# Mixture-of-kernels convolutions on one core: a new order for the first images

## The chip, the cores and the metric

One Trainium2 chip, one core. The metric is the time of the program on the device in microseconds (us). A run of the profiler gives in addition one execution with every instruction's time, counted from the start of the span.

## The reference

```python
x = x + L0(gn(x))      # x: 16 images x 32 channels x 96 x 96, f32; gn: each channel of an image to mean 0, variance 1

def L0(x):             # per image b
    gate = softmax(mean(x, (-2, -1)) @ gate_w.T + gate_b)       # 7 experts
    kw1  = einsum('be,eoihw->boihw', gate, experts_w1) + conv1_w   # 32 x 32 x 3 x 3, one set per image
    kb1  = gate @ experts_b1 + conv1_b
    kw2, kb2 = the same with w2, b2
    out1 = relu(conv3x3_same(x, kw1) + kb1)
    return x + conv3x3_same(out1, kw2) + kb2
```

## The kernel before, in words

An image lies on 128 partitions as 4 groups of rows times 32 channels: row 4k+g stands in group g as row k of 24. A 3x3 convolution then needs products with the partitions as they are (STRAIGHT) and with the two halves of 64 partitions exchanged (CROSSED). Both the image and the kernels are split into a high and a low f16 part (HI, LO), and three of the four products are made: `PRODUCTS = ((HI, HI), (HI, LO), (LO, HI))`, image part first. One convolution is 5 groups of output rows (`g`, one PSUM bank `pg[g]` each), and a group is 3 products x 3 column shifts x 2 sides = 18 matmuls of 128x64 weights on up to 480 columns (L375). Images are numbered 0 to 15.

**Steps of one image**, by engine:
- SyncE (SP) issues all transfers: `load` of the image (8 of 144 KB for images 0 and 1, 4 of 288 KB for the others), `cross1` (a1 to c1, the exchange of halves for the first convolution, 2 transfers), `store` (8).
- VectorE (DVE): `statistics` (6 bn_stats, L600), `aggregate` (L605 to L607), `channel_moments` (L615 to L618), `softmax_in` and `softmax_out` (L624 to L635), `mixture` for expert 0 to 6 (L645: `mix` = gate x kernels + mix, both convolutions in one instruction of 386 elements), `biases`, `weights` (L662: the low part of the weights; L665: two copies that exchange halves), `hidden_low` for each group (L672), `clear_rim` (L679), `finish` for each group (L688).
- TensorE (PE): `gather_rows` (L358, sums over the partition groups for the statistics), `logits` (L366), `conv1_group`, `conv2_group` (L375).
- ScalarE (ACT): `normalise` (L490, `xh`), `high_part` (L495, `a1` HI), `exponentials` (L509), `weights_high` (L518), `hidden` for each group (L533, two instructions), `cross2` (L549, two copies for the second convolution).
- GpSimd (POOL): `coefficients` (L839 to L849: 1/sqrt, bias, gate products), `low_part` (L858: `a1` LO = xh - HI, four instructions), `residual_bias` (L866), `residual` (L872).

Every engine runs its own list in the order in which it is written, and waits on semaphores, so an instruction that waits holds up everything written behind it on its engine. In the regular part each engine has a function `slot(s)` with the steps of several images around s; a loop of two laps over six slots and some slots written out before and behind it call it. On VectorE a slot holds `hidden_low` of image s, the mixture of image s+1, `finish` of image s-1 and the statistics of image s+2; on TensorE conv1 of s and conv2 of s-1.

**The beginning** is written out by hand. The expert kernels (14 sets and the two fixed ones) are loaded by ScalarE's queue, padded on VectorE (`pad_kernels(0)`, `(1)`, L702), transposed on TensorE (`transpose_kernels(0..7)`, L338, through banks pg0 to pg3) and copied to `bank` by ScalarE (even n, L479) and VectorE (odd n, L730). Only then does VectorE take the statistics of image 0, then those of image 1, and mix both convolutions of image 0, then of image 1. TensorE warms up with 7 dummy matmuls (L348), does the HI products of the first convolution of image 0 in all groups, then its LO products, then conv1 of image 1 group by group with `gather_rows(2)` behind group 0. Its slot(1) begins with `gather_rows(3)`, conv1 group 4 of image 1, and then conv2 of image 0. VectorE's slot(1) begins with `hidden_low(1, 0)`, behind which stands `aggregate(3)`.

Of the kernel before, what the change touches and what calls it, by code (L numbers as in the profile page):

```python
# [49 lines left out]
WARM = 7  # L50
# [40 lines left out]
def build(nc, x, w1, b1, w2, b2, ew1, eb1, ew2, eb2, gw, gb, out):  # L91
# [18 lines left out]
    with ctx:  # L110
# [51 lines left out]
        crossed1_high = [sem(f"crossed1_high{i}") for i in range(EARLY)]  # L162
# [61 lines left out]

        def run(step, s, offset, first, *args):


            t = s.plus(offset)
            if not isinstance(t.i, int):
                assert t.c >= first and t.c + (LAPS - 1) * RING < N  # L230
                step(t, *args)
            elif first <= t.number < N:
                step(t, *args)

        def schedule(slot, eng, begin, first, last, link=None, per_slot=0):
# [14 lines left out]
            for s in range(first + RING * LAPS, last + 1):  # L250
                slot(Sample(0, s))

# [4 lines left out]
        def _(sp):  # L257
# [32 lines left out]
            def cross1(t):  # L290


                if early(t):
                    parts = ((hi1_ok, HI, LO, crossed1_high[t.ring]), (lo1_ok, LO, 2, crossed1[t.ring]))
                else:
                    parts = ((lo1_ok, HI, 2, crossed1[t.ring]),)
                for ready, p0, p1, done in parts:
                    sp.wait_ge(ready, t.number + 1)
                    for half, d0 in ((0, 0), (1, 1)):
                        sp.dma_start(halves(c1[t.parity])[half][:, p0:p1, d0:d0 + NB, :].rearrange("p a b w -> p a (b w)"),  # L300
                                     halves(a1[t.parity])[half][:, p0:p1].rearrange("p a b w -> p a (b w)")
                                     ).then_inc(done, 16)

            load(Sample(0, 0))

            def slot(s):
                run(load, s, 2, 1)
                run(cross1, s, 0, 0)
# [10 lines left out]
        def _(pe):  # L319
# [8 lines left out]
            def transpose_kernels(n):  # L328
# [4 lines left out]
                if n >= 4:  # L333

                    pe.wait_ge(wt_act if n % 2 == 0 else wt_dve, (n - 4) // 2 + 1)
                for j in range(3):
                    kw, row = divmod(part * 3 + j, 2)
                    last = nc.tensor.transpose(  # L338
                        pg[n % 4][:, j * P:(j + 1) * P],
# [4 lines left out]
            def warm_up():  # L344

                pe.wait_ge(whi_ok, 1)
                for _ in range(WARM):
                    nc.tensor.matmul(pset[:, P:2 * P], ident[:, :], same[:, :], start=True, stop=True)  # L348
# [20 lines left out]
            def products(v, s, g, pairs, *sides):  # L369
                for image, weight in pairs:  # L370
                    if early(s) and v == 0 and g == 0 and image == LO:
                        wait_low_part(s)
# [16 lines left out]
            def conv1_group(s, g):  # L389
                if g == 0:  # L390

                    pe.wait_ge(w_ok, s.number + 1)
                    if early(s):
                        pe.wait_ge(crossed1_high[s.ring], 32)
                    else:
                        wait_low_part(s)

                if s.at_least(2):
                    pe.wait_ge(fin_ok, (s.number - 2) * GRP + g + 1)
                else:  # L400
                    pe.wait_ge(hid_ok, g + 1)
                products(0, s, g, PRODUCTS, *conv1_sides(s, g)).then_inc(conv1_ps, 1)

            def first_conv1():

                s = Sample(0, 0)
                pe.wait_ge(w_ok, 1)
                pe.wait_ge(crossed1_high[0], 32)
                pe.wait_ge(wt_act, 4)
                pe.wait_ge(wt_dve, 4)  # L410
                for g in range(GRP):
                    products(0, s, g, PRODUCTS[:2], *conv1_sides(s, g))
                for g in range(GRP):
                    products(0, s, g, PRODUCTS[2:], *conv1_sides(s, g)).then_inc(conv1_ps, 1)

            def conv2_group(s, g):
                if g == 0:
# [3 lines left out]
                    pe.wait_ge(rim_ok, 2 * (s.number + 1))  # L421

# [10 lines left out]
            for n in range(8):  # L433
# [15 lines left out]
            def slot(s):  # L449
# [5 lines left out]
                run(conv1_group, s, 0, 1, 4)  # L455
# [11 lines left out]
        def _(act):  # L467
# [8 lines left out]
            def copy_kernels(n):  # L476
# [4 lines left out]
                              pg[n % 4][:, 0:3 * P].rearrange("p (j e o) -> p e j o", j=3, e=4),  # L481
                              WS).then_inc(wt_act, 1)

            def normalise(t):

                c = col[t.ring]
                act.wait_ge(coef_ok, t.number + 1)
                if t.at_least(2):
                    act.wait_ge(lo1_ok, t.number - 1)
                nc.scalar.activation(xh[t.parity][:, :, :], img[t.ring][:, :, :], ACT.Identity,  # L490
                                     bias=c[:, NBIAS:NBIAS + 1], scale=c[:, RSTD:RSTD + 1]).then_inc(xh_ok, 1)
# [6 lines left out]
            def high_part(t):  # L498
                act.wait_ge(coef_ok, t.number + 1)
                if t.at_least(2):  # L500
                    act.wait_ge(conv1_ps, (t.number - 1) * GRP)
                else:
                    act.wait_ge(pads_ok, 1)
                high_rows(t, 0, NB).then_inc(hi1_ok, 1)
# [7 lines left out]

            def weights_high(t):
                act.wait_ge(mix_ok, t.number + 1)
# [40 lines left out]
            for n in range(0, 8, 2):  # L555
                copy_kernels(n)
            act.wait_ge(coef_ok, 1)
            act.wait_ge(pads_ok, 1)
            high_rows(Sample(0, 0), 0, NB // 2)
            exponentials(Sample(0, 0))  # L560
            high_rows(Sample(0, 0), NB // 2, NB).then_inc(hi1_ok, 1)
# [350 lines left out]
```

## Time and profile before

| | |
|---|---|
| median of 3 runs | 372.83 us (371.85 to 376.41) |
| profiled execution, its own time | 373.65 us |
| its span | 371.8 us |
| PE busy | 320.5 us (86%) |
| DVE busy | 301.0 us (81%) |
| ACT, POOL busy | 252.6 us (68%), 199.6 us (54%) |
| mean granted TensorE clock | 0.97 of full speed |

Busy time is that of an engine's own instructions, without the waits. A chain of waits is followed back from the last instruction; the timeline of an engine gives each instruction's start, length, and behind it in brackets the idle time before it with what ended it.

### The profile page before, as it was taken

The page shows a single profiled execution, that of the slowest core. Times are in us where ns is not written, and L with a number is a line of the kernel's source. Part 1 is how long each engine was busy: PE and PEld are TensorE (multiplying, and loading weights), DVE is VectorE, ACT ScalarE, POOL GpSimd, SP SyncE. Part 2 cuts the span into 40 slices and gives each one's busy share as a digit, 9 for nine tenths or more (in the row PEclk, how much of TensorE's full clock was granted, in tenths as well). Part 3 has the DMA queues.
Part 4 walks back from the last instruction along what each step waited for, and adds up shares of the span by engine and source line. Part 5 has one row for each costly group of instructions (what it writes and reads, how often), then busy time and mean ns, then how long its engine had stood idle before and what let it go on. Part 6 is the DMA issues. An engine that isn't in the chain of part 4 may idle for free.

```text
span 371.8 us, 8541 instructions
## 1 busy us (share of the span) xinstructions
PE 320.5 (86%) x2983; PEld 198.4 (53%) x2983; DVE 301.0 (81%) x679; ACT 252.6 (68%) x278; POOL 199.6 (54%) x236
## 2 busy tenths in 40 slices
PE   2328773599999997999997999989999999999994
PEld 2216532356465754565554557555556555676552
DVE  3699945699979998899988799998999898796432
ACT  1155229877877887797877578887778787866720
POOL 8039417492928484666648084847576674933000
PEclk9999968599999999999999899999999999999999
DMA  9942990607989596949795795969697967194055
GB/s 194 219 74 56 229 189 2 130 3 189 198 191 194 136 234 151 219 116 220 168 203 127 175 194 150 220 150 230 147 203 165 213 148 178 42 216 112 18 130 127
DMA packets 107148, 58.19 MB, mean 157 GB/s; under 512 B 102497, under 2 KB 103009, under 8 KB 107105
## 3 DMA queue, kind: packets, MB, share of 16 engines
q1 hardware_dynamic: 106304, 57.03, 72.3%
q10 hardware_dynamic: 608, 0.59, 0.6%
q8 instruction: 26, 0.43, 0.5%
q14 instruction: 18, 0.14, 0.1%
q0 software_dynamic: 192, 0.01, 0.0%
HBM read 19.47 MB, written 18.87 MB: 103 GB/s over the span
## 4 chain that ended last, share of the span: by engine, by line
PE 38%; DVE 26%; DMA 11%; issue 9%; SPq 9%; ACT 3%; POOL 2%; ACTq 0%; DVEq 0%; POOLq 0%
PE pg L375 36%; DMA c<-a 10%; DVE mix L645 6%; DVE a L672 5%; DVE img L688 4%; SPq L273 4%; SPq L287 3%; DVE wts L662 3%; DVE stats L600 2%; SPq L300 2%; PE pg L338 2%; POOL a L858 1%; DMA natural<-in_L_conv_conv_w 1%; PE pstat L358 1%; DVE wts L665 1%
## 5 line engine op out<-in xcount | busy, mean ns | idle before, releaser
L375 PE MATMUL pg<-a,wts 128*64 128x480 f16 (+1 forms) x1440 | 295.2, 364 | 15.1 <-DMA c<-a 9.2
L375 PE MATMUL pg<-c,wts 128*64 128x480 f16 (+1 forms) x1440 | 300.7, 369 | 0.0
L375 PEld LDWEIGHTS pg<-c,wts 128*64 128x64 f16 x1440 | 155.3, 110 | 72.6 <-issue 1.1
L375 PEld LDWEIGHTS pg<-a,wts 128*64 128x64 f16 x1440 | 155.8, 110 | 52.1 <-issue 15.3
L858 POOL TENSOR_TENSOR a<-xh,a 128x576 f16<-128x576 f32 x64 | 85.3, 1364 | 12.9 <-POOL col L866 8.5
L533 ACT ACTIVATE hid<-pg,col 128x480 f32<-128x480 f32 x80 | 52.4, 656 | 40.8 <-PE pg L375 26.1
L549 ACT COPY c<-a 64x2352 f32<-64x2352 f32 x32 | 68.9, 2153 | 16.3 <-DVE a L672 13.2
L645 DVE SCALAR_TENSOR_TENSOR mix<-bank,gate,mix 128x386 f32<-128x386 f32 x96 | 74.0, 771 | 2.4
L839 POOL TENSOR_TENSOR col<-col,minus_half 128x1 f32<-128x1 f32 x16 | 13.5, 845 | 113.6 <-DVE col L618 113.6
L672 DVE TENSOR_TENSOR a<-hid,a 128x480 f16<-128x480 f32 x80 | 55.5, 695 | 20.8 <-ACT a L533 19.1
L872 POOL TENSOR_SCALAR img<-img,col 128x1152 f32<-128x1152 f32 x32 | 58.4, 1834 | 0.1
L688 DVE SCALAR_TENSOR_TENSOR img<-pg,img 128x480 f32<-128x480 f32 (+1 forms) x80 | 47.1, 631 | 12.7 <-PE pg L375 10.2
L533 ACT ACTIVATE a<-pg,col 128x480 f16<-128x480 f32 x80 | 52.6, 657 | 0.0
L600 DVE BATCH_NORM_STATS2 stats<-img 128x6 f32<-128x384 f32 x96 | 45.6, 544 | 0.1
L490 ACT ACTIVATE xh<-img,col 128x2304 f32<-128x2304 f32 x16 | 36.9, 2306 | 10.0 <-POOL col L840 10.0
L495 ACT ACTIVATE a<-img,col 128x2304 f16<-128x2304 f32 (+1 forms) x17 | 37.3, 2194 | 6.5 <-POOL col L840 6.5
L662 DVE TENSOR_TENSOR wts<-mix,wts 128x384 f16<-128x384 f32 x16 | 20.6, 1290 | 0.3 <-ACT wts L518 0.3
L358 PE MATMUL pstat<-triples,same 128*128 128x12 f32 x32 | 6.9, 290 | 15.4 <-DVE triples L607 15.4
L518 ACT CAST wts<-mix 128x384 f16<-128x384 f32 x16 | 8.2, 512 | 16.0 <-DVE mix L645 16.0
L358 PEld LDWEIGHTS pstat<-triples,same 128*128 128x128 f32 x32 | 5.4, 211 | 21.4 <-DVE triples L607 16.0
L665 DVE COPY wts<-wts 64x768 f16<-64x768 f16 x32 | 13.2, 414 | 0.8
L615 DVE COPY col<-pstat 128x1 f32<-128x1 f32 x16 | 2.5, 157 | 13.3 <-PE pstat L358 13.0
(61 smaller groups left out, 146.0 us busy)
## 6 DMA issues: line engine op xcount, KB each, us to landing
c<-a SPq DMA_DIRECT2D x28, 588.0 KB, 8.7
img<-in_x SPq DMA_DIRECT2D x56, 288.0 KB, 5.6
out<-img SPq DMA_DIRECT2D x60, 180.0 KB, 3.0
out<-img SPq DMA_DIRECT2D x60, 108.0 KB, 2.4
c<-a SPq DMA_DIRECT2D x8, 294.0 KB, 5.3
img<-in_x SPq DMA_DIRECT2D x16, 144.0 KB, 5.0
out<-img SPq DMA_DIRECT2D x4, 120.0 KB, 2.1
out<-img SPq DMA_DIRECT2D x8, 60.0 KB, 1.8
```

Of the source, the lines that this page charges most:

```text
L375: last = nc.tensor.matmul(pg[g][side * 64:side * 64 + 64, at:at + nb * W].rearrange("p (b w) -> p b w", w=W), wts[s.c % WSETS][kind][:, v, ...
L490: nc.scalar.activation(xh[t.parity][:, :, :], img[t.ring][:, :, :], ACT.Identity, bias=c[:, NBIAS:NBIAS + 1], scale=c[:, RSTD:RSTD + 1]).t ...
L495: return nc.scalar.activation(a1[t.parity][:, HI, b0:b1, 1:1 + W], img[t.ring][:, b0:b1, :], ACT.Identity, bias=c[:, NBIAS:NBIAS + 1], sca ...
L533: last = nc.scalar.activation(o, pg[g][:, 0:SPG * W].rearrange("p (b w) -> p b w", w=W), ACT.Relu, bias=c[:, B1:B1 + 1], scale=HS / WS)
L549: last = nc.scalar.copy(d, a[:, :, first:first + NB * RP // 2])
L600: last = nc.vector.bn_stats(stats[t.ring][:, j, :], flat[:, j * SC:(j + 1) * SC])
L645: nc.vector.scalar_tensor_tensor(out=mix[:, (e + 1) % 2, :, :], in0=bank[:, e, :, :], scalar=gate[t.ring][:, e:e + 1], in1=bank[:, E, :, : ...
L662: link(nc.vector.tensor_tensor(st[:, :, LO, :], mix[:, E % 2, :, 0:TAPS], st[:, :, HI, :], ALU.subtract))
L672: nc.vector.tensor_tensor(a2[s.parity][:, LO, j0:j1, 1:1 + W], hid[g_parity(s, g)][:, :, :], a2[s.parity][:, HI, j0:j1, 1:1 + W], ALU.subt ...
L688: nc.vector.scalar_tensor_tensor(out=r, in0=pg[g][:, 0:(b1 - b0) * W].rearrange("p (b w) -> p b w", w=W), scalar=1.0 / (WS * HS), in1=r, o ...
L858: last = nc.gpsimd.tensor_tensor(a1[t.parity][:, LO, b0:b1, 1:1 + W], xh[t.parity][:, b0:b1, :], a1[t.parity][:, HI, b0:b1, 1:1 + W], ALU. ...
L872: last = nc.gpsimd.tensor_scalar(img[t.ring][:, b0:b1, :], img[t.ring][:, b0:b1, :], c[:, RS1:RS1 + 1], c[:, RB:RB + 1], ALU.mult, ALU.add)
```

## The change

The kernel's regular slots stay. What is written ahead of them is replaced:

- **Statistics between the kernel steps.** VectorE takes the two halves of image 0's statistics (`statistics_first(0)`, `(1)`) before and behind `pad_kernels(0)`, and its moments between the copies of the first kernels; the kernels of the second convolution come behind.
- **One convolution at a time.** For images 0 and 1 `mixture_early`, `weights_high_early`, `weights_early` handle one convolution `v` each: 193 elements instead of 386, twice as many instructions.
- **High products first.** `early_conv1` does the two products with the image's HI part for all five groups, then the LO products, for image 1 as well as for image 0. All of conv1 of image 1 now stands ahead of slot(1).
- **Halves.** `high_part`, `normalise` and `low_part` of images 0 and 1 signal by halves of the rows (`hi_half`, `xh_half`, `lo_half`), and each crossing is issued for each part (HI, LO) and each half: 8 transfers for an image instead of 4, of half the size.
- The loads of images 2 and 3 are issued behind crossings; the warm-up is 8 matmuls; two of the transposes go through banks pg4 and pset.

```diff
@@ SyncE
             load(Sample(0, 0))
+            load(Sample(0, 1))
+            cross1_early(Sample(0, 0), HI, 0)
+            cross1_early(Sample(0, 0), HI, 1)
+            load(Sample(0, 2))
+            cross1_early(Sample(0, 0), LO, 0)
+            cross1_early(Sample(0, 0), LO, 1)
+            cross1_early(Sample(0, 1), HI, 0)
+            cross1_early(Sample(0, 1), HI, 1)
+            load(Sample(0, 3))
+            cross1_early(Sample(0, 1), LO, 0)
+            cross1_early(Sample(0, 1), LO, 1)
...
-            schedule(slot, sp, -2, 2, 17)
+            schedule(slot, sp, 2, 2, 17)
@@ TensorE
+            def early_conv1(s, g, part):
+
+                if part == HI:
+                    if g == 0:
+                        pe.wait_ge(w_ok, weight_sets(s, 0))
+                        pe.wait_ge(crossed1_high[s.ring][0], 32)
+                    elif g == 2:
+                        pe.wait_ge(crossed1_high[s.ring][1], 32)
+                    if s.known(0):
+                        pe.wait_ge(wt_act, 4 if g == GRP - 1 else 2)
                     else:
+                        pe.wait_ge(hid_ok, g + 1)
+                    products(0, s, g, PRODUCTS[:2], *conv1_sides(s, g))
+                else:
+                    if g == 0:
+                        pe.wait_ge(lo_half, s.number + 1)
+                        pe.wait_ge(crossed1_low[s.ring], 32)
+                    elif g == 2:
                         wait_low_part(s)
...
-            for n in range(8):
+            for n in range(4):
                 transpose_kernels(n)
             gather_rows(Sample(0, 0))
             transpose_table()
             logits(Sample(0, 0))
+            transpose_kernels(4)
+            transpose_kernels(5)
+            warm_up()
+            early_conv1(Sample(0, 0), 0, HI)
+            early_conv1(Sample(0, 0), 1, HI)
+            transpose_kernels(6)
+            transpose_kernels(7)
+            early_conv1(Sample(0, 0), 2, HI)
             gather_rows(Sample(0, 1))
+            for g in range(3, GRP):
+                early_conv1(Sample(0, 0), g, HI)
             logits(Sample(0, 1))
-            warm_up()
-            first_conv1()
-            conv1_group(Sample(0, 1), 0)
+            for g in range(GRP):
+                early_conv1(Sample(0, 0), g, LO)
+            for g in range(GRP):
+                early_conv1(Sample(0, 1), g, HI)
             gather_rows(Sample(0, 2))
-            conv1_group(Sample(0, 1), 1)
-            conv1_group(Sample(0, 1), 2)
-            conv1_group(Sample(0, 1), 3)
+            for g in range(GRP):
+                early_conv1(Sample(0, 1), g, LO)
             logits(Sample(0, 2))
@@ ScalarE
+            copy_kernels(0)
+            copy_kernels(2)
+            high_early(Sample(0, 0), 0)
             exponentials(Sample(0, 0))
+            high_early(Sample(0, 0), 1)
+            normalise_early(Sample(0, 0), 0)
+            weights_high_early(Sample(0, 0), 0)
+            normalise_early(Sample(0, 0), 1)
+            copy_kernels(4)
+            copy_kernels(6)
+            high_early(Sample(0, 1), 0)
+            high_early(Sample(0, 1), 1)
             exponentials(Sample(0, 1))
+            weights_high_early(Sample(0, 0), 1)
+            hidden(Sample(0, 0), 0)
+            normalise_early(Sample(0, 1), 0)
+            hidden(Sample(0, 0), 1)
+            normalise_early(Sample(0, 1), 1)
+            weights_high_early(Sample(0, 1), 0)
+            hidden(Sample(0, 0), 2)
+            hidden(Sample(0, 0), 3)
+            hidden(Sample(0, 0), 4)
+            normalise(Sample(0, 2))
+            high_part(Sample(0, 2))
+            weights_high_early(Sample(0, 1), 1)
+            cross2(Sample(0, 0), 0)
+            cross2(Sample(0, 0), 1)
+            exponentials(Sample(0, 2))
@@ VectorE
+            first, second, third = Sample(0, 0), Sample(0, 1), Sample(0, 2)
             row_constants()
+            statistics_first(0)
             pad_kernels(0)
+            statistics_first(1)
+            aggregate(first)
+            repeat_table()
             copy_kernels(1)
+            channel_moments(first)
             copy_kernels(3)
+            copy_table()
             pad_kernels(1)
+            softmax_in(first)
+            softmax_out(first)
+            mix_and_bias(first, 0, 0, E)
+            weights_early(first, 0)
             copy_kernels(5)
+            statistics(second)
+            aggregate(second)
             copy_kernels(7)
...
+            channel_moments(second)
+            mix_and_bias(first, 1, 0, 5)
+            softmax_in(second)
+            mix_and_bias(first, 1, 5, E)
+            softmax_out(second)
+            mix_and_bias(second, 0, 0, E)
+            hidden_low(first, 0)
+            weights_early(second, 0)
+            weights_early(first, 1)
+            statistics(third)
+            hidden_low(first, 1)
+            aggregate(third)
+            clear_rim(first, 0)
+            hidden_low(first, 2)
+            channel_moments(third)
+            hidden_low(first, 3)
+            hidden_low(first, 4)
+            clear_rim(first, GRP - 1)
+            mix_and_bias(second, 1, 0, E)
+            softmax_in(third)
+            weights_early(second, 1)
             statistics(Sample(0, 3))
@@ GpSimd
             coefficients(Sample(0, 0))
+            low_part(Sample(0, 0))
             coefficients(Sample(0, 1))
...
+            residual_bias(Sample(0, 0))
+            low_part(Sample(0, 1))
+            residual(Sample(0, 0))
+            coefficients(Sample(0, 2))
```

## Rows read from the trace of the kernel before

**Rows 1.** Windows: stretch, length, busy us of each engine, PEclk, DMA share, GB/s.

```profile
80.00:100.00 20.00, 20.00 (x198) 12.57 (x196) 19.05 (x44) 15.82 (x18) 12.36 (x14) 1.00 0.78 168
46.00:52.90 6.90, 3.66 (x18) 2.04 (x18) 2.71 (x8) 1.22 (x2) 0.00 (x0) 0.51 1.16 217
```

**Rows 2.** Timeline of DVE where the regular slots begin.

```profile
53.41 0.16 DVE L615 COPY col<-pstat 128x1 f32<-128x1 f32 x1 [4.63 <-PE pstat L358]
...
67.50 0.66 DVE L672 TENSOR_TENSOR a<-hid,a 128x480 f16<-128x480 f32 x1 [3.64 <-ACT a L533]
```

**Rows 3.** Timeline of PE: its first matmuls and its two long waits.

```profile
7.26 2.80 PE L338 MATMUL pg<-ident,padded 128*128 128x128 f32 x12 [7.26 <-DVE padded L702]
...
29.69 3.35 PE L348 MATMUL pset<-same,ident 128*128 128x128 f32 x14
33.46 0.53 PE L375 MATMUL pg<-a,wts 128*64 128x384 f16 x1 [0.42 <-DVE wts L665]
...
49.24 0.50 PE L375 MATMUL pg<-a,wts 128*64 128x384 f16 x1 [5.25 <-DMA c<-a]
...
68.83 0.60 PE L358 MATMUL pstat<-triples,same 128*128 128x12 f32 x2 [9.51 <-DVE triples L607]
```

**Rows 4.** Timeline of DVE: statistics, softmax and mixture of image 0.

```profile
6.17 0.94 DVE L702 COPY padded<-natural 128x288 f32<-128x288 f32 x2 [2.69 <-DMA natural<-in_L_conv_conv_w]
...
14.95 2.86 DVE L600 BATCH_NORM_STATS2 stats<-img 128x6 f32<-128x384 f32 x6
...
19.25 0.16 DVE L615 COPY col<-pstat 128x1 f32<-128x1 f32 x1 [0.41 <-PE pstat L358]
...
22.88 0.17 DVE L624 SCALAR_TENSOR_TENSOR logit<-pgate,gbias 128x7 f32<-128x7 f32 x1
...
24.88 0.62 DVE L645 SCALAR_TENSOR_TENSOR mix<-bank,gate,mix 128x386 f32<-128x386 f32 x1
```

**Rows 5.** Timeline of POOL: the coefficients of image 0 and the two first low parts.

```profile
19.87 0.58 POOL L839 TENSOR_TENSOR col<-col,minus_half 128x1 f32<-128x1 f32 x1 [10.85 <-DVE col L618]
...
21.44 0.21 POOL L849 TENSOR_TENSOR gwp<-table,col 128x7 f32<-128x7 f32 x1
...
29.12 5.40 POOL L858 TENSOR_TENSOR a<-xh,a 128x576 f16<-128x576 f32 x4
35.17 5.80 POOL L858 TENSOR_TENSOR a<-xh,a 128x576 f16<-128x576 f32 x4 [0.65 <-ACT xh L490]
```

**Rows 6.** Timeline of DVE beside those two low parts, and the copies without one.

```profile
30.80 2.60 DVE L665 COPY wts<-wts 64x768 f16<-64x768 f16 x2
...
33.64 0.90 DVE L635 TENSOR_SCALAR gate<-expo,col 128x7 f32<-128x7 f32 x1
...
36.86 1.48 DVE L645 SCALAR_TENSOR_TENSOR mix<-bank,gate,mix 128x386 f32<-128x386 f32 x1
...
43.86 0.72 DVE L665 COPY wts<-wts 64x768 f16<-64x768 f16 x2
```

**Rows 7.** Timeline of ACT: one half of a high part, weights, one group of hidden, cross2.

```profile
23.57 1.33 ACT L495 ACTIVATE a<-img,col 128x1152 f16<-128x1152 f32 x1
...
42.72 0.51 ACT L518 CAST wts<-mix 128x384 f16<-128x384 f32 x1 [7.70 <-DVE mix L645]
...
61.63 4.31 ACT L549 COPY c<-a 64x2352 f32<-64x2352 f32 x2
...
66.81 0.65 ACT L533 ACTIVATE a<-pg,col 128x480 f16<-128x480 f32 x1
```

**Rows 8.** DMA issues that start in 0.7 to 3.2 us, in 3.5 to 6.2 us, and in 24 to 30 us.

```profile
img<-in_x SPq DMA_DIRECT2D x5, 144.0 KB, 5.0
...
img<-in_x SPq DMA_DIRECT2D x5, 144.0 KB, 6.2
...
c<-a SPq DMA_DIRECT2D x2, 294.0 KB, 3.8
```

**Rows 9.** Waits of PE in 40 to 110 us: for whom, us in total, times, longest.

```profile
PE pg L375 <- DVE img L688: 1.6, 1, 1.6
```

More of the change, by code:

```diff
@@ L580, in slot @@
                 run(exponentials, s, 2, 2)
[L582 removed]
+            schedule(slot, act, 1, 2, 15)
         @block.vector
@@ L589, in _, with bn_rows @@
             nc.vector.memset(padded[:, :, :, :, 0:5:4, :].rearrange("p v e k h c -> p (v e k) h c"), 0.0)
+            def bn_rows(t, j0, j1):
+                flat = img[t.ring][:, :, :].rearrange("p b w -> p (b w)")
+                for j in range(j0, j1):
+                    last = nc.vector.bn_stats(stats[t.ring][:, j, :], flat[:, j * SC:(j + 1) * SC])
+                return last
             def statistics(t):
@@ L593, in statistics, with statistics_first @@
                     dve.wait_ge(x_half[t.ring], LOAD)
-                else:
-                    dve.wait_ge(x_in[t.ring], LOAD * (t.lap + 1))
-                flat = img[t.ring][:, :, :].rearrange("p b w -> p (b w)")
-                for j in range(STAT):
-                    if early(t) and j == STAT // 2:
-                        dve.wait_ge(x_in[t.ring], LOAD)
-                    last = nc.vector.bn_stats(stats[t.ring][:, j, :], flat[:, j * SC:(j + 1) * SC])
-                link(last)
+                dve.wait_ge(x_in[t.ring], LOAD * (t.lap + 1))
+                link(bn_rows(t, 0, STAT))
+            def statistics_first(h):
+                t = Sample(0, 0)
+                dve.wait_ge((x_half, x_in)[h][t.ring], LOAD)
+                last = bn_rows(t, h * STAT // 2, (h + 1) * STAT // 2)
+                if h == 1:
+                    link(last)
             def aggregate(t):
@@ new lines, in weights_early @@
+            def weights_early(t, v):
+                dve.wait_ge(whi_ok, weight_sets(t, v))
+                st, cr = wts[t.c % WSETS][STRAIGHT], wts[t.c % WSETS][CROSSED]
+                link(nc.vector.tensor_tensor(st[:, v, LO, :], mix[:, E % 2, v, 0:TAPS], st[:, v, HI, :], ALU.subtract))
+                for a, b in ((0, 1), (1, 0)):
+                    last = nc.vector.tensor_copy(halves(cr)[a][:, v].rearrange("p a b -> p (a b)"),
+                                                 halves(st)[b][:, v].rearrange("p a b -> p (a b)"))
+                last.then_inc(w_ok, 1)
@@ L745, in _ @@
+            aggregate(second)
             copy_kernels(7)
-            statistics(Sample(0, 0))
-            aggregate(Sample(0, 0))
-            repeat_table()
-            channel_moments(Sample(0, 0))
-            copy_table()
-            statistics(Sample(0, 1))
-            softmax_in(Sample(0, 0))
-            aggregate(Sample(0, 1))
-            softmax_out(Sample(0, 0))
-            mixture(Sample(0, 0), 0)
-            mixture(Sample(0, 0), 1)
-            channel_moments(Sample(0, 1))
@@ L758, in _ @@
-            for e in range(2, E):
-                mixture(Sample(0, 0), e)
-            biases(Sample(0, 0))
-            softmax_in(Sample(0, 1))
-            weights(Sample(0, 0))
-            softmax_out(Sample(0, 1))
-            for e in range(E):
-                mixture(Sample(0, 1), e)
-            biases(Sample(0, 1))
-            weights(Sample(0, 1))
-            statistics(Sample(0, 2))
-            aggregate(Sample(0, 2))
-            hidden_low(Sample(0, 0), 0)
-            channel_moments(Sample(0, 2))
@@ L859, in low_part @@
                                                    a1[t.parity][:, HI, b0:b1, 1:1 + W], ALU.subtract)
-                if q1 == PARTS:
-                    last.then_inc(lo1_ok, 1)
+                    if early(t) and q == PARTS // 2 - 1:
+                        last.then_inc(lo_half, 1)
+                last.then_inc(lo1_ok, 1)
             def residual_bias(t):
```

192 lines of the change are left out of this document (104 added, 88 removed).

## The prediction

> **What bounds the kernel now.** I read the windows by stretches first, then each engine's timeline of the first 105 us, then the waits. From 80 us on, TensorE is busy all the time and VectorE for 19.05 of 20 us [rows 1]: the regular slots are bound by these two together, and nothing of them is changed. So the question is only how much earlier the regular slots come under way. Two waits of TensorE mark the beginning: 5.25 us ahead of 49.24, for the crossing of image 1, and 9.51 us ahead of 68.83, for `aggregate(3)` [rows 3]. The second one is the important one. `gather_rows(3)` stands at the head of slot(1) and waits for `aggregate(3)`, which stands behind `hidden_low(1,0)` on VectorE; that one had waited 3.64 us for ScalarE until 67.50 [rows 2]. From 67.50 VectorE works without a pause of over 0.2 us until beyond 103, and TensorE's only other long wait up to 110 (1.6 us, at 101.5) is for VectorE's `finish` [rows 9]. So the start of `hidden_low(1,0)`, 67.50 before, is the point to follow: what it gains, the end gains.
>
> ScalarE reached it so: `channel_moments(2)` at 53.41 [rows 2] behind `gather_rows(2)`, coefficients, then in its own order hidden, xh, hidden, high part, cross2, hidden(1,0).
>
> **The change, step by step** (times from the start of the span).
>
> Image 0's statistics. Transfers of 144 KB that were issued early landed after 5.0 us, the next ones after 6.2 us [rows 8], and there are 16 in 10.7 us of issuing, so the halves are there at about 8 and 11. `statistics_first(0)` runs 8.0 to 9.45 (half of 2.86 [rows 4]), and `pad_kernels(0)`, which had begun at 6.17 [rows 4], now stands behind it: 9.45 to 10.4. That costs 3.3 us on the transposes: the first twelve take 2.80 us [rows 3], now 10.5 to 13.3. The second half of the statistics ends at 12.35, the triples 0.7 later at 13.1, `gather_rows(0)` must wait for the transposes and ends at 13.95. `channel_moments` starts at 14.05, where it had started at 19.25 [rows 4]: 5.2 us earlier. The coefficients take 0.95 us from there (19.87 to 20.7 [rows 5]): 15.5. The gate products end 1.9 us after the moments (21.65 [rows 5] against 19.78), 16.5; logits, softmax and exponentials take 2.0 more: the mixture of image 0 starts at 18.45, where it was 24.2.
>
> One convolution at a time. A mixture of 386 elements takes 0.62 us and one every 0.65 [rows 4]; the same form on 7 elements takes 0.17 [rows 4]. So 193 elements lie between 0.31 (half) and 0.40 (0.17 plus half of the rest); I take 0.38, one every 0.41. Seven would end at 21.3.
>
> Here is the point on which the sum turns. Beside the low part, whose four instructions take 5.4 to 5.8 us [rows 5], VectorE's instructions took as long as POOL's, whatever their own size: a mixture 1.48 instead of 0.62, a copy 1.30 (2.60 for two) instead of 0.36 (0.72 for two), the gate of 7 elements 0.90 instead of 0.23 [rows 6]. They alternate, one of VectorE with one of POOL. An instruction of half size saves nothing there: I take 1.35 each (bounds 0.75, half of the whole one's interval of 1.52, and 1.5). bn_stats, and instructions that read PSUM, keep their times. The Trainium skill ("SBUF — State Buffer", section "SBUF: two separate sides") calls the shared port pair an exclusive lock, held for the whole instruction, and not a bandwidth split. By a split the four half mixtures below would cost 0.75 each and the sum would come out 2.4 us shorter; the rows are on the lock's side.
>
> xh's first half is there at 20.45: high half (1.33 [rows 7]) 15.5 to 16.85, exponentials to 17.95, and two halves more of 1.25. POOL's low part begins there, so the last two mixtures of seven meet it: mix at 23.2 instead of 21.3. ScalarE's cast of half size is 0.35 (0.51 whole [rows 7]), then `weights_early` in a pause of POOL, 0.4 and two copies of 0.2: 24.5. TensorE's first products start there, 33.46 before [rows 3]: 9 us earlier. The crossing of a half (3.8 us for the whole [rows 8]) has landed by 24, and the clock is up by then: before, it took from 29.69 to 35.8 after the start of the warm-up, and now matmuls run from 17.1 to 22.4. (If it isn't, 1.2 us more.)
>
> Image 1. HI groups 0 and 1 (six pairs of matmuls each, a pair in 0.204: the 198 of 20 us [rows 1] are 99 pairs; 2.45 together) to 26.95, transposes 6 and 7 to 28.4, HI group 2 to 29.6, `gather_rows(1)` to 30.2; VectorE is ready by then (copy 5, statistics and aggregate end at 28.7, copy 7 at 29.3). Moments 30.2 to 30.75, coefficients with mixtures beside them 1.2, at 31.9, gate products 33.8, logits 34.2, softmax_in 34.5. ScalarE: two high halves to 34.4, exponentials 35.0, cast at 35.7, hidden(0,0) 36.8 (two of 0.65 less overlap [rows 7], 1.1), xh half 38.05, hidden(0,1) 39.15, xh half 40.4. VectorE: last two mixtures of convolution 1 to 35.4, softmax_out 36.0, and the seven of image 1's first convolution: five to 38.05, two beside image 1's low part to 40.75. Then `hidden_low(0,0)` and the subtraction of weights_early(1,0) meet the third and fourth instruction of that low part (1.4 each, instead of 0.65 and 0.4), its copies and weights_early(0,1) are free, 1.2: **45.0**. Only then can TensorE begin HI of image 1, for its wait counts both weight sets. Before, conv1 of image 1 began at 49.24, so of the 9 us 4 are left.
>
> TensorE has been idle since its LO products of image 0 ended at 37.3. Before, after 5.25 us of such idleness, the granted clock was 0.51 in 46.0 to 52.9 [rows 1], the lower level of 1.2 GHz, and rose 3.7 us after the restart. So HI of image 1 is 6.1 us plus 1.9: 53.0. And `gather_rows(2)` now stands behind all five HI groups, not behind one conv1 group: moments at 53.5, against 53.41 before [rows 2]. Here the 4 us are gone.
>
> From there ScalarE's list is shorter, since hidden(0,3) and (0,4) are done: coefficients at 55.1, xh and high part 2.2 each to 59.5, cast 59.9, cross2 4.3 [rows 7] to 64.2, exponentials, hidden(1,0) 65.7. But VectorE has weights_early(1,1) ahead of it: cast at 59.9 meets low part 2, which begins at 59.6, with three instructions (1.35 each, 64.0), then statistics(3), 2.86: 66.8. So `hidden_low(1,0)` starts at 66.7, **0.8 us earlier** than 67.50. TensorE comes to conv2 of image 0 at about 68.6 (73.4 before, since conv1 group 4 was behind the gather) and is 2 to 3 us further ahead, which is worth nothing while VectorE is late: it waited for `finish` already [rows 9].
>
> Everything else is hidden: 8 crossings instead of 4 and image 2's later load cost SP about 4.7 us of issuing, but LO of image 0 has until 34.2 and LO of image 1 until 53.5.
>
> **The sum.** The profiled execution took 373.65 us (span 371.8), 0.8 above the median of 372.83. 373.65 - 0.8 = 372.85; against the median 372.0.
>
> **Rivals.**
> (a) Fewer collisions. If VectorE gets in ahead of POOL, or half mixtures share, four mixtures are 0.95 shorter each and the two behind them 1.7 together: 5.5 us, and the copies at 60 to 64 give up to 2 more but then ScalarE's 65.7 less 5.5 decides. Gain about 6: 366.8. For it: the starts of low part and of the last mixtures are only 0.1 to 0.5 us apart in my sum. Against it: every low part of the trace met work of VectorE. With the clock not falling before HI of image 1, 1.9 more: 364.9.
> (b) Slower: the whole of image 1's first mixture falls beside its low part. That happens when softmax_out(1) is 2 us later than I have it, since xh of image 1 doesn't wait for it. Then seven mixtures instead of two cost 1.35: 5 x 0.94 = 4.7 later, 376. If all of HI of image 1 also goes at 1.2 GHz, 4.2 more: 380.
> (c) The convolution that starts 9 us earlier is worth nothing at all and the extra issuing, the smaller instructions and `gather_rows` behind five groups just balance: that is next to my forecast, 373.
> (d) TensorE's lead counts after all: if VectorE catches up in the slots, the end moves by TensorE's 2.5 us: 370.3. Or the later meetings of crossings with stores (PE waits about 2 us for a crossing at 143 in the trace) fall otherwise, one more or one less: 2.2 either way.
>
> **How the numbers follow.** Forecast, with (c) and (d), 364.9 left out: 0.60 (368.5 to 374.5). (a) 0.25, a part of 0.13 beyond 2%. (b) 0.15, of it 0.07 beyond 2%. A measurement of this kernel tells about 2% (7.5 us) from no change. Faster 0.15, same 0.78, slower 0.07. Range 366.0 to 376.5, from (a) to (b).
>
> **What would show it.** In the profile after: first L600 at about 8 and L615 at 14; first matmul of the convolution near 24.5; mixtures of 0.38 alone and of about 1.3 beside the low part; conv1 of image 1 near 45 at a clock of 0.5; the second L358 gather of 53; `hidden_low(1,0)` near 67; then the same slots. Wrong it is if the regular slots take another length per image, or if `hidden_low(1,0)` is off by more than 3 us.

## The result: 0.6% slower, for the moments of image 2 come 4.6 us late

The changed kernel takes 376.74 us in the median of 20 runs (374.37 to 381.07); the kernel before took 374.67 us in the median of its 20 runs. The ratio is 1.0063 with a 95% interval of 1.0037 to 1.009: a small loss, but clear of no change. (Medians here and below are over all runs; the ratios leave out the few that are over 1.5% above the fastest of the same kernel.) The profiled execution took 376.97 us with a span of 375.2, against 373.65 and 371.8 before.

The profile after, VectorE's timeline up to the first weights (start, length, instruction, and in brackets the idle time before it):

```profile
8.11 1.48 DVE L668 BATCH_NORM_STATS2 stats<-img 128x6 f32<-128x384 f32 x3 [4.64 <-DMA img<-in_x]
9.51 0.87 DVE L814 COPY padded<-natural 128x288 f32<-128x288 f32 x2
10.85 1.48 DVE L668 BATCH_NORM_STATS2 stats<-img 128x6 f32<-128x384 f32 x3 [0.47 <-DMA img<-in_x]
...
13.77 0.16 DVE L696 COPY col<-pstat 128x1 f32<-128x1 f32 x1
...
18.28 0.42 DVE L735 SCALAR_TENSOR_TENSOR mix<-bank,gate 128x193 f32<-128x193 f32 x1
18.74 4.44 DVE L735 SCALAR_TENSOR_TENSOR mix<-bank,gate,mix 128x193 f32<-128x193 f32 x6
...
23.99 0.52 DVE L759 COPY wts<-wts 64x384 f16<-64x384 f16 x2
```

The moments (L696) are there at 13.77 instead of 19.25 [rows 4], the mixture begins at 18.28, and the weights are ready at 24.5. A half mixture is 0.42 us alone; of the six in the second row four take that and two take 1.3, beside the low part.

TensorE's timeline: its first matmul of conv1, and the first one of image 1.

```profile
24.57 0.53 PE L409 MATMUL pg<-a,wts 128*64 128x384 f16 x1 [3.62 <-DVE wts L759]
...
48.75 0.53 PE L409 MATMUL pg<-a,wts 128*64 128x384 f16 x1 [9.98 <-DVE wts L759]
```

The convolution begins 8.9 us earlier than before [rows 3], but image 1's begins at 48.75 against 49.24: behind image 0 TensorE is idle for 9.98 us, where it was 5.25. Both starts find the clock down. Windows of the two starts (stretch, length, busy us of PE, PEld, DVE, ACT, POOL, PEclk, DMA share, GB/s), with a stretch behind the second:

```profile
24.60:29.60 5.00, 5.00 (x25) 2.91 (x26) 3.95 (x10) 0.59 (x2) 2.44 (x2) 0.50 1.07 204
48.80:54.00 5.20, 5.20 (x29) 3.51 (x31) 4.91 (x12) 1.21 (x2) 0.00 (x0) 0.50 1.14 212
54.10:57.60 3.50, 3.50 (x35) 2.33 (x31) 0.00 (x0) 1.12 (x2) 0.00 (x0) 1.00 0.00 0
```

25 and 29 matmuls in 5.0 and 5.2 us at a clock of 0.50 (1.2 GHz), 35 in 3.5 us at 1.00. And VectorE from the weights of image 1 to the regular slots:

```profile
37.82 4.63 DVE L735 SCALAR_TENSOR_TENSOR mix<-bank,gate,mix 128x193 f32<-128x193 f32 x6
42.48 0.15 DVE L744 TENSOR_SCALAR col<-mix 128x1 f32<-128x1 f32 x1
42.55 1.52 DVE L784 TENSOR_TENSOR a<-hid,a 128x480 f16<-128x480 f32 x1
43.98 1.38 DVE L757 TENSOR_TENSOR wts<-mix,wts 128x192 f16<-128x192 f32 x1
45.40 1.52 DVE L759 COPY wts<-wts 64x384 f16<-64x384 f16 x2
46.95 1.18 DVE L757 TENSOR_TENSOR wts<-mix,wts 128x192 f16<-128x192 f32 x1
48.17 0.52 DVE L759 COPY wts<-wts 64x384 f16<-64x384 f16 x2
...
58.02 0.16 DVE L696 COPY col<-pstat 128x1 f32<-128x1 f32 x1 [4.11 <-PE pstat L394]
...
64.62 1.31 DVE L757 TENSOR_TENSOR wts<-mix,wts 128x192 f16<-128x192 f32 x1 [0.97 <-ACT wts L569]
65.97 2.40 DVE L759 COPY wts<-wts 64x384 f16<-64x384 f16 x2
68.40 2.86 DVE L668 BATCH_NORM_STATS2 stats<-img 128x6 f32<-128x384 f32 x6
71.30 0.66 DVE L784 TENSOR_TENSOR a<-hid,a 128x480 f16<-128x480 f32 x1
```

Here is where it is lost. The moments of image 2 (L696) come at 58.02 instead of 53.41 [rows 2], after VectorE has waited 4.11 us for the gather on TensorE, and `hidden_low(1,0)`, the last row, comes at 71.30 instead of 67.50: 3.8 us later, and the span is 3.4 us longer. The work that VectorE's rows show beside it stands in POOL's timeline:

```profile
20.41 2.56 POOL L972 TENSOR_TENSOR a<-xh,a 128x576 f16<-128x576 f32 x2 [4.10 <-ACT xh L533]
24.96 2.44 POOL L972 TENSOR_TENSOR a<-xh,a 128x576 f16<-128x576 f32 x2 [1.99 <-ACT xh L533]
...
39.67 5.49 POOL L972 TENSOR_TENSOR a<-xh,a 128x576 f16<-128x576 f32 x4 [2.44 <-ACT xh L533]
45.15 2.78 POOL L987 TENSOR_SCALAR img<-img,col 128x1152 f32<-128x1152 f32 x2
...
64.48 4.99 POOL L972 TENSOR_TENSOR a<-xh,a 128x576 f16<-128x576 f32 x4 [0.83 <-POOL col L981]
```

From 39.67 to 47.93 POOL is never idle: behind the low part of image 1 comes the residual of image 0 at once.

### The profile page after: what moved, and what is told of

The parts are those of the page before. It is cut to its first block, busy times and chain, and to the rows that moved or that the text cites. A ratio compares the mean times of both kernels' runs of the same rounds, so it can differ in the third digit from the quotient of the medians.

```text
span 375.2 us, 8585 instructions
## 1 busy us (share of the span) xinstructions
PE 320.6 (85%) x2985; PEld 197.9 (53%) x2985; DVE 308.7 (82%) x699; ACT 254.3 (68%) x283; POOL 197.6 (53%) x236
## 4 chain that ended last, share of the span: by engine, by line
PE 40%; DVE 30%; issue 10%; DMA 9%; SPq 8%; POOL 1%; ACT 1%; DVEq 0%; POOLq 0%
PE pg L409 38%; DMA c<-a 7%; DVE mix L722 6%; DVE a L784 5%; DVE img L800 4%; SPq L302 3%; DVE wts L774 3%; DVE mix L735 3%; SPq L288 2%; DVE stats L668 2%; DMA img<-in_x 2%; DVE wts L759 1%; SPq L308 1%; DVE wts L757 1%; DVE wts L777 1%
## 5 line engine op out<-in xcount | busy, mean ns | idle before, releaser
L608 ACT COPY c<-a 64x2352 f32<-64x2352 f32 x32 | 68.9, 2153 | 16.3 <-DVE a L784 13.2
L784 DVE TENSOR_TENSOR a<-hid,a 128x480 f16<-128x480 f32 x80 | 56.3, 705 | 12.7 <-ACT a L592 11.2
L722 DVE SCALAR_TENSOR_TENSOR mix<-bank,gate,mix 128x386 f32<-128x386 f32 x84 | 63.0, 750 | 2.0
L533 ACT ACTIVATE xh<-img,col 128x2304 f32<-128x2304 f32 (+1 forms) x18 | 37.7, 2094 | 14.6 <-POOL col L951 14.5
L774 DVE TENSOR_TENSOR wts<-mix,wts 128x384 f16<-128x384 f32 x14 | 19.4, 1386 | 0.0
L735 DVE SCALAR_TENSOR_TENSOR mix<-bank,gate,mix 128x193 f32<-128x193 f32 x24 | 13.8, 573 | 0.8
L696 DVE COPY col<-pstat 128x1 f32<-128x1 f32 x16 | 2.5, 158 | 14.0 <-PE pstat L394 13.9
L374 PE MATMUL pg<-ident,padded 128*128 128x128 f32 x18 | 4.5, 425 | 10.5 <-DVE padded L814 10.5
```

The costliest lines, as they stand in the source:

```text
L533: return nc.scalar.activation(xh[t.parity][:, b0:b1, :], img[t.ring][:, b0:b1, :], ACT.Identity, bias=c[:, NBIAS:NBIAS + 1], scale=c[:, RS ...
L608: last = nc.scalar.copy(d, a[:, :, first:first + NB * RP // 2])
L722: nc.vector.scalar_tensor_tensor(out=mix[:, (e + 1) % 2, :, :], in0=bank[:, e, :, :], scalar=gate[t.ring][:, e:e + 1], in1=bank[:, E, :, : ...
L774: link(nc.vector.tensor_tensor(st[:, :, LO, :], mix[:, E % 2, :, 0:TAPS], st[:, :, HI, :], ALU.subtract))
L784: nc.vector.tensor_tensor(a2[s.parity][:, LO, j0:j1, 1:1 + W], hid[g_parity(s, g)][:, :, :], a2[s.parity][:, HI, j0:j1, 1:1 + W], ALU.subt ...
```

## The experiments

All are edits of the changed kernel and compute the same. "h" is the start of `hidden_low(1,0)` in the profile, "rest" the span less h; the ratio is to the kernel before, with its 95% interval. Kernels e1 to e4, e5 to e8 and e9 to e11 were timed together, each group on one chip, and e12 on a fourth. The kernel before was timed beside each group, with medians of 374.22, 374.33, 373.61 and 376.05 us; so kernels of different groups are compared by their ratios, where 0.01 is 3.7 us.

h is read from one execution of each kernel, and chance is in it: with 8 dummies and almost the same code ahead of them, the moments of image 1 came between 30.67 and 32.47 us in the seven kernels that have them.

| | conv1 of image 1 | moments of image 2 | h | span | rest | median us | ratio |
|---|---|---|---|---|---|---|---|
| before | 49.24 | 53.41 | 67.50 | 371.8 | 304.3 | 374.67 | 1 |
| changed | 48.75 | 58.02 | 71.30 | 375.2 | 303.9 | 376.74 | 1.0063 (1.0037 to 1.009) |
| e1 gather earlier | 48.47 | 53.87 | 67.17 | 370.2 | 303.0 | 372.57 | 0.9963 (0.9932 to 0.9994) |
| e2 18 dummies | 46.12 | 54.42 | 67.71 | 370.0 | 302.3 | 372.64 | 0.9963 (0.9932 to 0.9994) |
| e3 26 in the gap | 47.33 | 56.54 | 69.82 | 374.7 | 304.9 | 375.98 | 1.0065 (1.0039 to 1.0091) |
| e4 low part later | 42.30 | 52.56 | 65.85 | 369.4 | 303.6 | 372.65 | 0.9963 (0.9938 to 0.9989) |
| e5 40 in the gap | 47.08 | 55.37 | 68.65 | 374.3 | 305.7 | 376.55 | 1.0054 (1.0019 to 1.0089) |
| e6 pad first | 48.81 | 58.16 | 71.44 | 375.6 | 304.2 | 376.32 | 1.0048 (1.0012 to 1.0084) |
| e7 = e1+e2+e4 | 41.43 | 48.48 | 62.43 | 365.3 | 302.9 | 366.46 | 0.9788 (0.9748 to 0.9829) |
| e8 five edits | 41.29 | 48.34 | 61.35 | 365.2 | 303.9 | 368.82 | 0.9845 (0.9811 to 0.9879) |
| e9 = e7 + statistics(3) | 41.05 | 48.10 | 61.10 | 363.2 | 302.1 | 365.28 | 0.9789 (0.9738 to 0.9841) |
| e10 = e7 + 20 in the gap | 41.57 | 48.63 | 62.58 | 367.2 | 304.6 | 369.72 | 0.9917 (0.9879 to 0.9954) |
| e11 = e7 again | 41.72 | 48.77 | 62.72 | 369.1 | 306.4 | 367.84 | 0.9845 (0.9788 to 0.9901) |
| e12 = e9 with 8 dummies | 43.10 | 50.16 | 63.16 | 368.9 | 305.7 | 369.95 | 0.9855 (0.9811 to 0.99) |

**e1: the gather ahead of three of the five groups.**

```diff
             for g in range(GRP):
                 early_conv1(Sample(0, 1), g, HI)
-            gather_rows(Sample(0, 2))
+                if g == 1:
+                    gather_rows(Sample(0, 2))
```

> gather_rows(2) stands behind HI group 1 of image 1 instead of behind group 4. My theory (the end follows hidden_low(1,0) on VectorE, which follows the moments of image 2, which follow gather_rows(2)): the gather runs at about 53.6 instead of 57.6 us, hidden_low(1,0) at about 67.4 instead of 71.3, and the whole is 3.5 to 4 us shorter than the changed kernel (about 373, just under the kernel before). Rival (TensorE's late start of image 1's convolution sets the end, not the statistics of image 2): TensorE's work is the same, so no change within 0.5 us.

```profile
53.87 0.16 DVE L697 COPY col<-pstat 128x1 f32<-128x1 f32 x1 [0.25 <-PE pstat L394]
...
67.17 0.66 DVE L785 TENSOR_TENSOR a<-hid,a 128x480 f16<-128x480 f32 x1
```

VectorE's timeline: its wait of 4.11 us is down to 0.25, h is 4.1 us earlier and the ratio 0.0100 lower, 3.7 us. TensorE has the same work and begins image 1 at 48.47 instead of 48.75, so the rival is out: the place of one small gather in TensorE's list cost more than the whole loss. With this one line put right the change is a small gain over the kernel before.

**e2: TensorE kept busy up to its first convolution.**

```diff
-WARM = 8
+WARM = 18
```

> 18 dummy matmuls instead of 8 ahead of the first convolution, so that TensorE isn't idle for the 3.6 us up to 24.6. My theory: the granted clock doesn't fall at 23.4, the HI products of image 0 run at 0.204 us a pair at once, gather_rows(1) is over at 30.2 instead of 32.4, and hidden_low(1,0) and the end come about 2 us earlier. Rival (the weights of image 1 wait for the softmax and the collisions, not for that gather): TensorE has more room, hidden_low(1,0) moves by less than 0.5.

Windows of the first 2.6 us of conv1 in e2:

```profile
24.60:27.20 2.60, 2.58 (x25) 1.71 (x25) 2.60 (x6) 0.65 (x2) 2.19 (x2) 1.00 1.26 220
```

25 matmuls in 2.6 us, where the changed kernel needed 5.0. Moments of image 1 at 29.77 instead of 32.40, h 3.6 earlier (I had expected 2), the ratio 0.0100 lower. In all six kernels with 18 dummies those moments come between 29.42 and 30.11, ahead of every one of the seven with 8 and 1.8 us earlier on average. Of the 3.6 in h, 2.6 are there at these moments; the other 1.0 comes from image 1's products, where the clock came back 3.1 us after their start instead of 5.3, which the edit didn't aim at. The rival (weights of image 1 wait for other things) is out: the gather of image 1 stands behind those products and is on the chain.

**e3 and e5: TensorE kept busy ahead of image 1.** 26 and then 40 matmuls of the warm-up's kind behind the LO products of image 0:

```diff
                 early_conv1(Sample(0, 0), g, LO)
+            pe.wait_ge(wt_dve, 4)
+            for _ in range(26):      # e5: 40
+                nc.tensor.matmul(pset[:, P:2 * P], ident[:, :], same[:, :], start=True, stop=True)
```

> 26 dummy matmuls in TensorE's idle 10 us between LO of image 0 and HI of image 1. My theory: the clock stays up, HI of image 1 takes 6.2 us instead of 8.9, gather_rows(2) and hidden_low(1,0) come 2.7 us earlier and so does the end. Rival (the clock there falls whatever TensorE does, or the lost time is hidden): no change, or longer by the overshoot of the dummies.

> 40 dummy matmuls instead of 26 in the idle stretch ahead of HI of image 1, since the 26 ended 4 us before it. They take 0.234 us each, 9.4 us, so TensorE waits under 1 us. My theory: now the clock stays up, HI of image 1 takes 6.2 us instead of 8.9, hidden_low(1,0) comes at about 68.5 instead of 71.3 and the end 2 to 3 us earlier than in the changed kernel. Rival (the clock falls anyway, whatever TensorE does there): HI again 8.8 us, no change.

Windows of the start of image 1's products, in e3:

```profile
47.30:52.50 5.20, 5.17 (x28) 3.51 (x30) 4.98 (x12) 1.21 (x2) 0.00 (x0) 0.50 1.07 209
```

and in e5:

```profile
47.10:50.90 3.80, 3.80 (x36) 2.58 (x36) 3.73 (x9) 0.20 (x1) 0.00 (x0) 1.00 0.98 210
```

In e3 the dummies ended 4.0 us early and the clock had fallen at the start: 28 matmuls in 5.2 us, no test of the theory. What e3 gained in h (1.5) it had gained ahead of the dummies, where the clock came back at 28.6 instead of 30.2. In e5 the clock stayed: 36 in 3.8 us. But HI group 3 then had to wait 1.0 us, for its bank is freed by `hidden(0,3)`, behind `hidden_low(0,1)` and the statistics on VectorE. So HI took 7.9 us instead of 8.9, a gain of 1.0 and not of 2.7; the other 1.7 of the 2.65 in h came, as in e3, from a clock that was back at 28.5. h was 68.65, and yet the median is 376.55: nothing. The rest is 305.7 us instead of 303.9.

The traces show where that went. From h to the moments of image 9 it is 122.2 us in e5 and 121.9 in the changed kernel, and to those of image 10 146.5 and 144.3. Between them lies the start of the loop's second lap. TensorE's timeline there, in e5:

```profile
205.58 0.34 PE L409 MATMUL pg<-a,wts 128*64 128x384 f16 x1 [3.59 <-issue]
```

and in the changed kernel:

```profile
206.14 0.34 PE L409 MATMUL pg<-a,wts 128*64 128x384 f16 x1 [1.82 <-DVE img L800]
...
209.14 0.40 PE L409 MATMUL pg<-c,wts 128*64 128x480 f16 x1 [1.38 <-issue]
```

In e5 the wait is 3.59 us in one piece (1.82 + 1.38 = 3.20 before), and behind it the clock is 0.50 from 206.0 to 209.4, where it stays at 1.00 in the changed kernel: 0.4 us of wait and, by an estimate from that stretch, 1.7 us of clock, against 1.9 measured between the two moments. All four kernels with dummies in the gap ahead of image 1 have the longest single waits at this place (3.95 in e3, 3.59, 3.16 in e8, 2.79 in e10, against 1.8 to 2.5 in the ten others), each with 3.4 us at half clock behind it (as four of the ten others have too), and need 23.4 to 24.4 us between the moments of images 9 and 10, the ten others 21.7 to 23.1. So the place is shown. Why dummies at 37 us lengthen a wait at 200 isn't: the profile names no engine for it in e3 and e5, and POOL in e8 and e10.

**e4: POOL's low part of image 1 behind the weights.**

```diff
             residual_bias(Sample(0, 0))
+            pool.wait_ge(w_ok, 3)
             low_part(Sample(0, 1))
```

> The low part of image 1 on GpSimd waits until both first weight sets are written. My theory (VectorE's small instructions take as long as the instruction of GpSimd beside them): two half mixtures, hidden_low(0,0), the subtractions and the copies fall from 1.2 to 1.5 us each to their sizes alone, 5.5 us in all; conv1 of image 1 starts at about 43.3 instead of 48.75, hidden_low(1,0) near 66.5, and the end is 4 to 5 us earlier. Rival (they share by bandwidth, or the long times have another cause): conv1 of image 1 starts less than 2 us earlier, and the later low part costs as much.

VectorE's timeline in e4, to be read beside the same instructions of the changed kernel above:

```profile
36.09 2.70 DVE L735 SCALAR_TENSOR_TENSOR mix<-bank,gate,mix 128x193 f32<-128x193 f32 x6
...
38.90 0.65 DVE L784 TENSOR_TENSOR a<-hid,a 128x480 f16<-128x480 f32 x1
40.38 0.36 DVE L757 TENSOR_TENSOR wts<-mix,wts 128x192 f16<-128x192 f32 x1 [0.83 <-ACT wts L569]
40.77 0.52 DVE L759 COPY wts<-wts 64x384 f16<-64x384 f16 x2
41.32 0.36 DVE L757 TENSOR_TENSOR wts<-mix,wts 128x192 f16<-128x192 f32 x1
```

Six mixtures 2.70 instead of 4.63, hidden_low 0.65 instead of 1.52, the subtractions 0.36 instead of 1.38 and 1.18, the first two copies 0.52 instead of 1.52. That is 1.93 + 0.87 + 1.02 + 0.82 + 1.00 = 5.6 us. VectorE gives 0.83 of it back waiting for ScalarE's cast; conv1 of image 1 starts 6.45 earlier (1.7 of that were already there in the moments of image 1, by a clock that came back at 27.0 instead of 30.2, which the edit has no part in). So the long times come from POOL's work, and they move with it: beside the low part in its new place `hidden_low(0,1)` takes 1.36 instead of 0.66. That it is no even split of bandwidth is read from the sizes: instructions that take 0.26, 0.36, 0.42 and 0.65 alone all took 1.2 to 1.5 beside POOL's of 1.4. h gains 5.45 us and not 6.45, because HI groups then wait for `hidden` and the gather stays behind all five; the ratio is 0.0100 lower, 3.7 us.

**e6: the padding first.**

```diff
-            statistics_first(0)
             pad_kernels(0)
+            statistics_first(0)
```

> pad_kernels(0) again ahead of the first statistics, so the transposes start 3 us earlier. My theory (the first moments wait for the image's second half and its statistics, which end as late as the transposes): first moments at 13.5 to 13.8 as in the changed kernel, convolution at 24.4, end the same within 0.5 us. Rival (the kernels that became 3.3 us later are what the change lost): 2 to 3 us shorter.

First moments 13.70 against 13.77, conv1 at 24.49, h at 71.44, a median of 376.32 against 376.74. So the transposes that are 3.3 us later cost nothing, and the new place of the statistics is not at fault.

**e7 to e12: the edits together.**

> The three edits that helped alone, together: gather_rows(2) behind HI group 1, 18 dummies ahead of image 0, low part of image 1 behind the weights. My theory (the chain adds them up, but the gather now meets VectorE's aggregate of image 2, which ends 4.2 us behind the weights): conv1 of image 1 at about 40.5, moments of image 2 at 46 to 47, hidden_low(1,0) at 60 to 62 instead of 71.3, end 9 to 11 us earlier than the changed kernel, 366 or so. Rival (each removed the same loss): no better than 372.

> The three together, with 20 dummies ahead of HI of image 1 and statistics(3) moved ahead of weights_early(1,1), where VectorE waits for ScalarE. My theory: another 1 to 2 us of the clock if the gather isn't bound by VectorE there, and up to 1 us where statistics(3) is the last ahead of hidden_low(1,0): 364 to 366. Rival: no difference from the three, since VectorE and ScalarE set that stretch.

> The kernel of the three edits with statistics(3) ahead of weights_early(1,1), nothing else. My theory: VectorE is the last ahead of hidden_low(1,0) there by 1 us, so it comes at 61.4 instead of 62.4 and the end 1 us earlier, 365.5. Rival (this edit is what made the kernel of the five slower in its median): 368 to 369.

> The kernel of the three edits with 20 dummies ahead of HI of image 1, nothing else. My theory: the clock stays up for the first two groups but the gather then waits for VectorE, so hidden_low(1,0) stays at 62.4 and the end the same within 0.5. Rival (dummy matmuls there cost later, which would also explain that 40 of them brought hidden_low(1,0) 2.7 us forward in the changed kernel and nothing at the end): median 2 us above that of the three.

> The kernel of the three edits once more, beside the two others on the same chip, for its interval: 366.5 in both theories.

> gather_rows(2) behind HI group 1, low part of image 1 behind the weights, statistics(3) ahead of weights_early(1,1), but again 8 dummies ahead of image 0 as in the changed kernel. My theory (the 10 more dummies keep the clock up for image 0's products and bring the first gather of image 1 forward): without them moments of image 1 at 31 to 32 instead of 29.4, hidden_low(1,0) at 62.5 to 63.3 instead of 61.1, the end 1.5 to 2 us later than the kernel with them, 367. Rival (dummies cost later what they gain here): hidden_low(1,0) later, but the end the same as with them or earlier.

e7 has h at 62.43 and 366.46 us, 2.1% below the kernel before; e11, the same kernel on another chip, is 1.5% below it, so whether the gain reaches 2% is open. The three losses lie in series and mostly add up. In h it is 8.9 us; alone they gave 4.1, 3.6 and 5.5, but 1.7 of the last was clock that e2 mends too, in e7 the gather waits 1.4 us for VectorE's aggregate of image 2, as expected, and VectorE has `hidden_low(0,2)` beside POOL ahead of the moments, so they come 1.5 us behind the gather's start instead of 0.4. e9 is e7 with two lines exchanged:

```diff
-            weights_early(second, 1)
             statistics(Sample(0, 3))
+            weights_early(second, 1)
```

```profile
57.93 2.40 DVE L760 COPY wts<-wts 64x384 f16<-64x384 f16 x2
61.10 0.66 DVE L785 TENSOR_TENSOR a<-hid,a 128x480 f16<-128x480 f32 x1 [0.78 <-ACT a L593]
```

In its VectorE timeline h now waits 0.78 for ScalarE, so VectorE is no longer last there. At 365.28 us it has the lowest median of all, 2.56 below e11 on the same chip (I had expected 1); the intervals (0.9738 to 0.9841, and 0.9788 to 0.9901) overlap a little, and the first timing of that kernel, e7, has the same ratio as e9 (0.9788 and 0.9789). So a gain in time from this edit is likely and not shown. e12 shows the ten dummies' worth again in h: without them it is 2.1 later. The ratio is 0.9855 against 0.9789, 2.5 us; that speaks against its rival, but these intervals overlap too.

e10 and e8 have 20 dummies in the gap ahead of image 1. e10 has h as e11 has it (62.58 and 62.72), as expected, but its median is 1.9 higher; the ratios (0.9879 to 0.9954 against 0.9788 to 0.9901) overlap. e8 is e9 with these dummies: 368.82 us where I had expected 364 to 366, a ratio of 0.9845 against 0.9789. That dummies in this gap cost something at the end is likely from these pairs, though each alone is within the noise; the place where the traces lose it is the start of the second lap, as in e5.

How far "rest" can be trusted, e11 tells: the same kernel as e7, h within 0.3 us, and a rest 3.5 us longer. One reason is in its windows and waits of TensorE at 90 to 110 us:

```profile
98.80:102.20 3.40, 3.40 (x22) 2.45 (x19) 2.25 (x5) 0.80 (x4) 0.71 (x1) 0.50 0.94 228
```

```profile
PE pg L409 <- DVE img L801: 2.2, 1, 2.2
```

A wait of 2.2 us for `finish` is followed by 3.4 us at 1.2 GHz: the same wait was 1.6 in e7 and before [rows 9] and the clock held. The length of the wait alone doesn't decide it, for in e9 the clock held through a wait of 2.46 us ahead of 196.04. Half of 3.4 us, an estimate of what the half clock costs, is 1.7 of the 3.5.

## Why the prediction was wrong

I forecast 372.0 against a median of 372.83, a change of -0.8 us; it is +2.1 (a ratio of 1.0063), so beyond the range as a time, and with the other sign. The median of 20 runs of the kernel before is 374.67, 1.8 above the three I had; that is more than the 0.24 by which 376.74 lies beyond the range, and explains nothing of the sign. By my own sign, `hidden_low(1,0)` off by more than 3 us, the prediction is wrong: 66.7 forecast, 71.30 measured. Three terms between the weights of image 0 and the moments of image 2 failed; the rest of the chain came as forecast.

**The mechanism held.** h sets the end to within 4 us: over the fourteen profiled executions it runs from 61.10 to 71.44 while the rest stays within 302.1 and 306.4. The first half of the schedule was right to 0.3 us: moments 14.05 (13.77 measured), mixture 18.45 (18.28), weights 24.5 (24.5), last mixtures of image 0 beside the low part 1.35 each (1.31 and 1.28), a half mixture 0.38 (0.42). Image 1's convolution waited for both weight sets, the gather stood behind five groups, ScalarE's list was shorter, and `weights_early(1,1)` with its three instructions beside the low part (1.31, 1.20, 1.20) and statistics(3) came last, as written: from the moments of image 2 to h I had 13.2 us, and it is 13.28.

**Three terms were too small,** and they make up the 4.5 us by which the moments of image 2 are off (53.5 forecast, 58.02 measured):

- "the clock is up by then" at 24.5. It wasn't: 0.50 from 23.4 to 30.2, falling within 3.6 us without a matmul; I had matmuls up to 22.4, and the last dummy ended at 20.95. Moments of image 1 at 32.40 instead of 30.2: 2.2 us (0.5 to 2.3 over the seven kernels with 8 dummies). I had the case with 1.2 us in brackets and took the other. The row I took for it had only 0.42 us of idleness ahead of conv1 [rows 3], and even there the first matmul took 0.53 us. e2 shows this term's worth: with the clock up the moments came at 29.77.
- "its copies and weights_early(0,1) are free". They were not: one copy took 1.25 and the subtraction 1.18, since POOL goes from the low part straight to the residual of image 0 (45.15), which I had left out, though the diff lists it. From the last mixture to the start of image 1's convolution 6.3 us instead of 4.25: 2.0 us. e4 moved both behind the weights.
- HI of image 1 "6.1 us plus 1.9". It took 8.9, for the clock came back 5.3 us after the start instead of 3.7: 0.9 us.

The sum of these is 5.1; 0.5 came back between the moments and the last mixture of image 1, 10.05 us instead of 10.55, and the rest is rounding.

**Slips in the sum.** Rival (b) adds up to 372.0 + 4.7 = 376.7 and not 376, so the range ended below its own worst case; that the result of 376.74 meets 376.7 is luck, since (b) didn't happen. And 64.0 + 2.86 gives h at 66.9, not 66.7; conv2 of image 0 began at 72.97 before, not 73.4. None of these turns the sign.

**The lock.** That VectorE's instructions of 0.26 to 0.65 us take 1.2 to 1.5 because of POOL's work beside them is now shown by e4 and not only read from rows. It agrees with the Trainium skill ("SBUF — State Buffer", section "SBUF: two separate sides"), which calls the port pair an exclusive lock for the whole instruction; 1.25 for a copy that takes 0.26 alone is this case's number.

**The rivals.** (a), fewer collisions, didn't come; e4 made it, and had it been so the change would have gained. (b), seven mixtures instead of two beside the low part, didn't come either: it was two, as forecast, and the collisions that were too many stood behind the mixtures. (c) was nearest, and too mild. (d) was worth next to nothing: TensorE came to conv2 of image 0 at 73.17, no earlier than before (72.97), since it followed h; behind h that is 1.9 us instead of 5.5, and the rest is only 0.4 shorter. All three errors went the same way: I had taken the shorter case each time, the clock with the other one in brackets, the residual of image 0 without naming it at all.

## What to carry to other kernels

An early start is worth what it moves at the point where the regular loop takes over; follow that one instruction, and look at what stands ahead of each small producer in its engine's queue: here a gather of 0.4 us behind five groups cost 4 us. Splitting VectorE's instructions to get a first part sooner doubles their number, and beside a stream of GpSimd each cost a whole GpSimd instruction here, 1.2 to 1.5 us; so move GpSimd's work out of the way first. In an order written by hand, a gap ahead of TensorE's first real work costs clock, here 1.8 us on average for a gap of about 3; fill it, and check in the trace that the filling ends where the work begins. Then look at the rest of the run too: the dummies ahead of image 1 brought the handover forward, and the traces lose it again at the start of the loop's second lap.

## What the runs showed of the hardware that was not expected

The clock came back 5.6 us after the start of the convolution at 24.5, 5.3 after that at 48.8, and 3.7 in the kernel before. In e3 idleness of 4.0 us ahead of image 1 was enough to start at half clock; in e8 and e10 the clock held for the first groups and fell at the end of the next wait, of 2.9 us, or 0.7 us behind it. And POOL's residual, an instruction with one tensor input, holds up VectorE's subtraction (1.18 instead of 0.36) as its low part with two does.
